# A two-layer hybrid model on one core: orders searched anew, some expert sums moved to VectorE

**Profiler page.** The page is one execution under the profiler, slowest core; times in us unless marked ns, Lnnn a source line. Parts: engine busy times, 40 slices in busy tenths (PEclk is TensorE's granted clock), DMA queues, the critical chain, the costliest instruction groups (busy, mean ns, idle before and its releaser), DMA issues.

```text
span 915.4 us, 14063 instructions
## 1 busy us (share of the span) xinstructions
PE 871.5 (95%) x5282; PEld 738.6 (81%) x5282; DVE 558.2 (61%) x935; ACT 396.8 (43%) x873; POOL 405.9 (44%) x287
## 2 busy tenths in 40 slices
PE   7999999989998999999999999997999889999997
PEld 5987887878777989998676788986998768788886
DVE  5687542688739983219698796896214849543332
ACT  6262346533572333335637435333333343544332
POOL 3553220088306865636354663785654513211111
PEclk9999999999999999999998899999999979999999
DMA  9400000011001100022110111110002211000000
GB/s 285 100 1 1 1 1 1 1 69 47 24 1 47 58 13 24 1 89 76 66 47 24 47 47 47 48 47 12 24 1 93 93 47 58 1 1 12 1 1 13
DMA packets 20712, 35.90 MB, mean 39 GB/s; under 512 B 3062, under 2 KB 9636, under 8 KB 20644
## 3 DMA queue, kind: packets, MB, share of 16 engines
q1 hardware_dynamic: 20644, 35.00, 11.6%
HBM read 21.36 MB, written 13.63 MB: 38 GB/s over the span
## 4 chain that ended last, share of the span: by engine, by line
PE 81%; DVE 13%; issue 3%; ACT 1%; POOL 1%; SPq 0%; DMA 0%; DVEq 0%; POOLq 0%; ACTq 0%
PE bank L1274 79%; DVE sh_buf L1796 2%; PE bank L1300 1%; DVE w_a L2019 1%; DVE states L2017 1%; DVE state L1920 1%; DVE backs L2000 1%; DVE state L1931 1%; DVE normed L1664 0%; POOL rstd L905 0%; ACT sh_buf L1097 0%; DVE low L1702 0%; DVE work L1914 0%; DVE stats L1647 0%; DMA w_a<-in_Wo 0%
## 5 line engine op out<-in xcount | busy, mean ns | idle before, releaser
L1796 DVE TENSOR_TENSOR sh_buf<-sh_buf,bank 128x512 f32<-128x512 f32 x256 | 172.9, 684 | 266.8 <-PE bank L1274 214.1
L1274 PEld LDWEIGHTS bank<-w_down,sh_buf 128*128 128x128 f32 x2048 | 275.4, 195 | 54.4 <-DVE sh_buf L1796 30.5
L1274 PE MATMUL bank<-w_down,sh_buf 128*128 128x128 f32 x2048 | 296.3, 283 | 20.1 <-DVE sh_buf L1796 19.6
L1097 ACT ACTIVATE sh_buf<-bank 128x512 f32<-128x512 f32 x256 | 152.5, 599 | 275.9 <-PE bank L1274 216.7
L1274 PE MATMUL bank<-z_hi,w_lo 128*128 128x512 f32 x512 | 231.1, 451 | 0.8 <-ACT z_hi L1077 0.8
L1274 PE MATMUL bank<-z_lo,w_hi 128*128 128x512 f32 x512 | 204.4, 399 | 0.0
L1274 PE MATMUL bank<-z_hi,w_hi 128*128 128x512 f32 x512 | 204.3, 399 | 0.0
L981 POOL TENSOR_TENSOR x<-x,y_weighted 128x512 f32<-128x512 f32 x63 | 86.8, 1377 | 226.4 <-ACT y_weighted L1211 214.1
L1274 PEld LDWEIGHTS bank<-z_lo,w_hi 128*128 128x128 f32 x512 | 97.6, 191 | 24.2 <-DVE z_lo L1807 1.4
L1274 PEld LDWEIGHTS bank<-z_hi,w_lo 128*128 128x128 f32 x512 | 99.2, 194 | 13.3 <-issue 3.7
L1274 PEld LDWEIGHTS bank<-z_hi,w_hi 128*128 128x128 f32 x512 | 99.0, 193 | 9.0
(11 more groups left out here) (225 smaller groups left out, 960.0 us busy)
## 6 DMA issues: line engine op xcount, KB each, us to landing
trans_spill<-state SPq DMA_DIRECT2D x16, 512.0 KB, 2.6
backs<-trans_spill SPq DMA_DIRECT2D x16, 512.0 KB, 3.3
backs<-keep_spill SPq DMA_DIRECT2D x4, 1024.0 KB, 5.6
x<-in_x SPq DMA_DIRECT2D x4, 256.0 KB, 5.5
backs<-in_w_gate SPq DMA_DIRECT2D x4, 256.0 KB, 5.3
backs<-in_w_up SPq DMA_DIRECT2D x4, 256.0 KB, 5.6
keep_spill<-rkv SPq DMA_DIRECT2D x4, 256.0 KB, 2.5
keep_spill<-low SPq DMA_DIRECT2D x4, 256.0 KB, 2.6
```

The source lines that it names most:

```text
L1097: act.activation(s_buf[:, m % 2, :], bank_of("gate", m)[:], ACT.Silu).then_inc(S["silu_done"], 1)
L1274: return pe.matmul(dst, lhs, rhs, start=start, stop=stop, **kw)
L1796: dve.tensor_tensor(h_buf[:, m % 4, :], s_buf[:, m % 2, :], bank_of("up", m)[:], ALU.mult).then_inc(S["h_done"], 1)
```

**Old kernel.**

- time, median of 3 runs: 919.16 us (919.03 to 919.55)
- the profiled execution's own time: 917.1 us
- its span: 915.4 us
- mean granted clock of TensorE: 0.975 of full speed
- TensorE matmul busy: 871.5 us (95%)
- VectorE busy: 558.2 us (61%)
- ScalarE busy: 396.8 us (43%)
- GpSimd busy: 405.9 us (44%)
- TensorE idle in the first 30 us: 6.5 us
- TensorE idle in the last 15.4 us: 4.8 us

**Task.**

```python
def _ffn_ref(x):                                   # E = 8 experts, F = 512
    router_probs = softmax(x @ w_router)
    gate_weights = softmax(x @ w_gating / 0.1)
    g = einsum('bsh,ehf->ebsf', x, w_gate)
    u = einsum('bsh,ehf->ebsf', x, w_up)
    expert_out = einsum('ebsf,efh->ebsh', silu(g) * u, w_down)
    cw = router_probs * gate_weights
    cw = cw / (sum(cw, -1) + 1e-9)
    return einsum('ebsh,bse->bsh', expert_out, cw)

x = x + _attn_a_ref(_layernorm(x))   # state = kv + decay * state over 1024 tokens, layernorm, Wo
x = x + _ffn_ref(_layernorm(x))
x = x + _attn_b_ref(_layernorm(x))   # per token and head (16 heads of 8): an 8x8 state,
                                     # state = d*state - kn (a*kn . state) + v rk; thin MLPs (153, 64 wide)
x = x + _ffn_ref(_layernorm(x))
return x
```

**Patch.**

- Products with fewer than 128 rows or output rows are padded with zeros to 128 (the gate's 64-wide pair, the bias row of 3, the rest of the output MLP of 26).
- `finish` is split into two halves, with a task each in VectorE's order.
- The copy of the first block's transposed input goes from ScalarE to VectorE (`in_z`).
- `ADDS` marks 17 of the 64 expert sums: they are weighted and added by VectorE from PSUM (`add_expert`) in place of ScalarE's `weigh` and GpSimd's `add`. Before, it was one.
- The planner's durations, its model of the throttle (`slowed`) and all leads are new, so the order on each engine is another. Of the step sums T2 and W2 of the recurrence, 23 are on TensorE as before, but others.
- The filler products ahead of the `wo` product go from 8 to 14.

```diff
-PE_SUMS = dict(T2=[0, 1, 1, 0, 1, 1, 0, 1, 1, 1, 1, 1, 1, 1, 1, 0], W2=[0, 1, 1, 1, 1, 0, 1, 1, 1, 1, 1, 1, 1, 1, 1, 0])
+PE_SUMS = dict(T2=[1, 0, 1, 1, 1, 1, 0, 1, 0, 1, 1, 1, 1, 1, 1, 1], W2=[1, 1, 0, 1, 1, 0, 1, 1, 0, 1, 0, 1, 1, 1, 1, 1])
+ADDS = [1, 0, 0, 0, 0, 0, 0, 1, 1, 0, 0, 0, 0, 0, 0, 0, 0, 0, 0, 0, 0, 0, 0, 1, 0, 0, 0, 0, 0, 0, 0, 0, 0, 1, 0, 0, 0, 0, 1, 0, 0, 0, 0, 1, 0, 0, 0, 1, 1, 0, 1, 0, 0, 1, 0, 1, 0, 1, 1, 1, 0, 1, 0, 1]
...
-CHUNK_TIME = 2.48
-WEIGHT = dict(pe=1.47, act=1.36, dve=1.31, pool=1.14, sp=1.36)
+CHUNK_TIME = 2.50
+WEIGHT = dict(pe=1.47, act=1.45, dve=1.35, pool=1.29, sp=1.64)
...
-NEAR = 0.19
+NEAR = 0.13
...
+def added(e):
+    return on("dve" if ADDS[e] else "pool", "add", e)
...
+        if ADDS[e]:
+            out.append(dve(("add", e), 1.1, on("pe", "down", FC * e + FC - 1, 1), on("dve", "combine", e // E), *before))
+        else:
+            out += [act(("weigh", e, 0), 0.63, on("pe", "down", FC * e + FC - 1, 1), on("dve", "combine", e // E), *before),
+                    act(("weigh", e, 1), 0.63, on("act", "weigh", e, 0)),
+                    pool(("add", e), 1.26, on("act", "weigh", e, 1), port=True)]
...
-    out = [dve(("finish", u), 2.8, on("dve", "W5", last), on("pool", "T4", last), on("pe", "tokA", BU * u + 1, G - 1), *after, port=True)]
+    out = [dve(("finish", u, 0), 1.3, on("pool", "T4", last), on("pe", "tokA", BU * u + 1, G - 1), *after, port=True),
+           dve(("finish", u, 1), 2.3, on("dve", "W5", last), on("dve", "finish", u, 0), port=True)]
...
+def slowed(busy, now):
+
+    if now < WARM:
+        return 0.0
+    share = 0.0
+    for back in (0.4, 1.3, 2.1, 3.0):
+        last = now - back
...
-            if begin > WARM and sum(min(b, begin) - max(a, begin - GATE) for a, b in self.busy) < GATE / 2:
-                time *= 1.75
...
+            more = time * slowed(self.busy, begin)
+            time += more
...
-        b_row = sb("b_row", 3, 2 * C, dtype=F32R)
-        ones3 = sb("ones3", 3, P, dtype=F32R)
+        b_row = sb("b_row", P, 2 * C, dtype=F32R)
+        ones_r = sb("ones_r", P, P, dtype=F32R)
...
-                keep_busy(bank_named[name], 8)
+                keep_busy(bank_named[name], 14)
...
-                m = (P, P, P, 96, P, LOW)[k]
+                m = 96 if k == 3 else P
...
-                mm(dst[:, 0:2 * C], ones3[:], b_row[:], start=False)
-                mm(dst[:, 2 * C:3 * C], hid[0:LOW, 5, tok], b_low[0:LOW, 2, :]).then_inc(S["tokB_full"], 1)
+                mm(dst[:, 0:2 * C], ones_r[:], b_row[:], start=False)
+                mm(dst[:, 2 * C:3 * C], hid[:, 5, tok], b_low[:, 2, :]).then_inc(S["tokB_full"], 1)
...
-                    ins = mm(dst[:, tok], out_hid[0:ER + 1, 1, tok], b_o2r[0:ER + 1, :], start=False)
+                    ins = mm(dst[:, tok], out_hid[:, 1, tok], b_o2r[:], start=False)
...
+            def in_z(q):
...
+                for b in range(B):
...
+                    ins = dve.tensor_copy(dst, src)
...
-            def add_last():
...
+            def add_expert(q, e):
+
+                eg, j = E * q + e, q % BLOCKS
+                dve.wait_ge(S["y_full"], eg + 1)
+                if eg >= 1:
+                    dve.wait_ge(S["x_added"], eg)
+                dve.wait_ge(S["cw_rdy"], q + 1)
                 for i in range(G):
...
+                    ins = dve.scalar_tensor_tensor(out=xt(j)[:, i, :], in0=bank_of("y", eg)[:, i * P:(i + 1) * P],
+                                                   scalar=cw[:, q % 2, i, e:e + 1], in1=xt(j)[:, i, :], op0=ALU.mult, op1=ALU.add)
```

More of the change, by code:

```diff
@@ L147, in experts @@
         after = (on("pe", "down", g - 1, 1),) if g else ()
-        out.append(pe(("down", g, 0), 0.41, on("dve", "hidden", g), *after, takes=((("y", e), on("act", "weigh", e, 1) if e < PASSES * E - 1 else on("dve", "add_last")),) if f == 0 else ()))
+        out.append(pe(("down", g, 0), 0.41, on("dve", "hidden", g), *after, takes=((("y", e), on("dve", "add", e) if ADDS[e] else on("act", "weigh", e, 1)),) if f == 0 else ()))
         out.append(pe(("down", g, 1), 0.41, on("pe", "down", g, 0)))
[L150 to L157, removed]
+    for e in range(PASSES * E):
+        before = ((added(e - 1),) if e else ()) + ((on("dve", "combine", e // E),) if e % E == 0 else ())
+        if ADDS[e]:
[4 more added lines that the diff above has]
+                    pool(("add", e), 1.26, on("act", "weigh", e, 1), port=True)]
     return out
@@ L177, in norm @@
             dve((k + "norm", n), norm, on("pool", k + "stats", n), on("dve", k + "centre", n), port=True),
[L178 removed]
+            pe((k + "z", n), 0.44, on("dve", k + "norm", n), *z_after, takes=(((k + "z", n), freer or copied(kind, n)),)),
             act((k + "z", n), z_act, on("pe", k + "z", n))]
@@ L185, in attn_a @@
     for q in range(BLOCKS):
-        out += norm("in", q, (on("sp", "x", 0),) + ((on("dve", "fold"),) if q == 0 else ()) if q < BU else (on("pe", "gate", 2),), 1.3)
+        out += norm("in", q, (on("sp", "x", 0),) + ((on("dve", "fold"),) if q == 0 else ()) if q < BU else (on("pe", "gate", 2),), 1.05)
+    out = [o for o in out if (o.engine, o.key) != ("act", ("in_z", 0))]
+    out.append(dve(("in_z", 0), 0.85, on("pe", "in_z", 0), on("act", "in_z", 1)))
     for s in range(UNITS * B):
         u = s // B
-        ready = tuple(on("act", "in_z", BU * u + k) for k in range(BU)) + (on("sp", "w_a"),)
+        ready = tuple(copied("in", BU * u + k) for k in range(BU)) + (on("sp", "w_a"),)
         order = (on("pe", "r", s - 1),) if s else ()
@@ L229, in ffn_input @@
                   act(("ffn_copy", q), 0.6, on("dve", "ffn_low", q)),
-                  pe(("route", q), 0.5, on("act", "ffn_copy", q), takes=((("route", q), on("dve", "combine", q)),)),
+                  pe(("route", q), 0.81, on("act", "ffn_copy", q), takes=((("route", q), on("dve", "combine", q)),)),
                   dve(("logits", q), 0.5, on("pe", "route", q), *((on("dve", "combine", q - 1),) if q else ())),
-                  act(("exp", q), 0.46, on("dve", "logits", q), table="exp"),
-                  dve(("combine", q), 1.75, on("act", "exp", q), *((on("act", "weigh", E * (q - 1) - 1, 1),) if q >= 2 else ()))]
+                  act(("exp", q), 0.32, on("dve", "logits", q), table="exp"),
+                  dve(("combine", q), 1.33, on("act", "exp", q), *((added(E * (q - 1) - 1),) if q >= 2 else ()))]
 def front(j):
@@ L246, in front @@
         z_after += tuple(on("pe", kind, j - 1, i) for kind in ("tokA", "tokB") for i in range(G))
-    out = norm("front", j, (on("pool", "add", E * (j + 1) - 1),), 0.9, z_after)
+    out = norm("front", j, (added(E * (j + 1) - 1),), 1.25, z_after)
     for k in range(6):
-        out += [pe(("front_hidden", j, k), 0.95, on("act", "front_z", j), *((on("pe", "front_hidden", j, k - 1),) if k else ()),
+        out += [pe(("front_hidden", j, k), 0.88, on("act", "front_z", j), *((on("pe", "front_hidden", j, k - 1),) if k else ()),
                    takes=((("hid", j, k), on("act", "front_hidden", j, k)),)),
@@ L337, in chain @@
     for half in range(2):
-        out += [pe(("starts", u, half), 1.87, on("act", "link", u, last_link(u)), *((on("pe", "starts", u, 0),) if half else ()),
+        out += [pe(("starts", u, half), 1.01, on("act", "link", u, last_link(u)), *((on("pe", "starts", u, 0),) if half else ()),
                    takes=((("starts", u, half), on("act", "starts", u, half)),)),
-                act(("starts", u, half), 1.18, on("pe", "starts", u, half), *((on("act", "starts", u, 0),) if half else ()))]
+                act(("starts", u, half), 1.06, on("pe", "starts", u, half), *((on("act", "starts", u, 0),) if half else ()))]
     if u + 1 < UNITS:
-        out.append(dve(("restart", u + 1), 1.6, on("dve", "finish", u), on("sp", "spill", last), on("sp", "keepB", BU * u + 1)))
+        out.append(dve(("restart", u + 1), 1.75, on("dve", "finish", u, 1), on("sp", "spill", last), on("sp", "keepB", BU * u + 1)))
     return out
@@ L357, in back @@
                 dve(("y1", j, i), SUM, on("pool", "through", j, i), *((on("dve", "y1", j, i - 1),) if i else ()))]
-    out += norm("back", j, (on("dve", "y1", j, G - 1),), 1.25, stats=3.15, norm=2.95, port=True)
-    return out + [pe(("back_hidden", j), 1.87, on("act", "back_z", j),
+    out += norm("back", j, (on("dve", "y1", j, G - 1),), 1.1, stats=2.75, norm=2.6, port=True)
+    return out + [pe(("back_hidden", j), 1.92, on("act", "back_z", j),
                      takes=((("o_hid", j, 0), on("act", "back_hidden", j)), (("o_hid", j, 1), on("act", "back_hidden", j)))),
                   act(("back_hidden", j), 1.4, on("pe", "back_hidden", j), table="gelu"),
-                  pe(("back_out", j), 1.87, on("act", "back_hidden", j), takes=((("back_out", j), on("dve", "back_add", j)),)),
+                  pe(("back_out", j), 1.78, on("act", "back_hidden", j), takes=((("back_out", j), on("dve", "back_add", j)),)),
```

(83 more changed lines are left out.)

71 lines of the change are left out of this document (36 added, 35 removed).

**After the run.** Faster: a run takes 3.2% less time than it did.

| | before | after |
|---|---|---|
| time, median | 919.36 us (919.03 to 919.66, 4 runs) | 890.24 us (889.1 to 891.76, 4 runs) |
| ratio | | 0.9684, 95% interval 0.9667 to 0.9702 |
| span of the profiled execution | 915.4 us | 887.4 us |
| mean granted clock | 0.975 | 0.994 |

What follows compares the result with a forecast made beforehand. TensorE was taken to bound the kernel, busy 871.5 of 915.4 us; opening and tail (1 us), two-part finish (1 to 2), new order (6) and clock (2) made 919.2 - 10 = 909 us, range 897 to 920.

Steps and rivals of the forecast that it cites:

- the sum: Whole kernel: opening and tail 1 us, two-part finish 1 to 2, new order 6, clock 2, together 10 us off.
- the padded products move as many columns as before: TensorE: its own work hardly changes, so the gain must come out of the clusters of idle time.
- A fifth of the 32 us of idle time: TensorE's idle time between opening and tail: the new order wins back a fifth of it, 6 us.
- The clock: TensorE's granted clock, down to 0.89 or 0.96 in the idle clusters: 2 us gained along with the new order.
- three prices: Sixteen moved expert adds: some 22 us off GpSimd, 24 us off ScalarE, 18 us put on VectorE.
- Those late in the kernel: Eight moved adds in the last two of eight passes, where TensorE has no gap: worth nothing.
- The reason given: Last two passes: VectorE is busy in 8.8 of 30 us and TensorE has no gap.
- the early ones: Other eight moved adds: load an already late VectorE, but placed in its idle time let other engines' work come earlier.
- The rival of the forecast: VectorE's order: eight adds ahead of awaited hidden products each add 1.1 us, 919 + 9 = 928 us; slower: 0.17.
- The opening and the two-part finish: Opening (6.5 us idle) and tail (4.8 us) give perhaps 1 us, the two-part finish 1 to 2 us over two units.

**Why the prediction was wrong.**

Forecast were 909 us, in a range of 897 to 920 us; the kernel takes 890.24 us, 0.9684 of the time before. The direction was right, the size was not, and the largest single part was not in the sum at all.

**The main cause.** TensorE's own work became shorter. With the padding alone, in the old order, the kernel took 908.2 us against 918.7 us; with the new order kept and the thin products put back it took 905.65 us instead of 890.24 us. So the padding makes 10.5 to 15.4 us of the 29 us, depending on the order. The rest, 14 to 18 us, is the new order with its small parts and the moved adds together. These work as a pair: the adds moved in the old order gave nothing (909.6 against 908.2 us), and in the new order, without the adds, the padded kernel took 899.8 us. Without the padding the change would have come out at 905.65 us, 13 us under the kernel before on the same chip where the sum had 10, and inside the range. So it is the padding that carried the time out of it. That the rest came near was partly luck, since it came by the clock and hardly out of the idle time that the sum was built on: with the new order and the moved adds but thin products, idle time was 41.0 us instead of 43.9 us, and the clock's shortfall (span times one less the mean granted clock) 8.1 us instead of 22.9 us.

**The step that failed: "the padded products move as many columns as before", so TensorE's work hardly changes.** The columns are as many, but the pace is not. Eight products that alternate between 128 and 26 rows took 3.23 us from the first start to the next product's; padded to 128 rows they take 1.79 us, and with the thin ones merely grouped behind the others 2.07 us. So in this burst it is the change of the row count that costs, and it is recorded as busy time: the profile before showed 0.0 us idle ahead of these products. Four such bursts make 5.8 us. The low-rank products, groups of 128, 3 and 64 rows, give more: a group took 1.35 us and takes 0.77 us padded, some 9 us over 16 groups (an estimate). Outside of idle time and of the clock's shortfall TensorE's span went from 848.6 to 836.6 us. This could have been seen before: in the timeline of the kernel before, starts were 0.41 us apart in the burst and 0.22 us in the down products close by, which use all rows.

The Trainium skill, in "TensorE: Matmul & The Clock Gate", section "Why this matters for your kernels", says that a single product of 32 rows takes as long as one of 128. The trace agrees to a tenth: with the products grouped, eight instructions of 26 rows took 1.08 us and the eight of 128 rows ahead of them 0.99 us.

**"A fifth of the 32 us of idle time": not found.** Idle time is 45.5 us, 43.9 us before. What the new order did is to keep it there while TensorE got faster. In the old order the padding raised it to 56.1 us: TensorE was 13.7 us ahead near 500 us (some 8 us of it by the clock of these two executions) and then waited 9.25 us for a hidden product. VectorE had four operations of the recurrence ahead of it; they now fell beside GpSimd's products and took 9.1 us instead of 3.2 us. A bound on the gain that is read off the idle time holds only while the bounding engine's own work stays as it is.

**The clock: 2 us forecast, several times as much found.** The shortfall fell from 22.9 to 5.3 us in the profiled runs; over all runs the mean clock was 0.979 before (13 runs) and 0.991 after (4 runs), some 11 us by these means. Not all of it is time won, since TensorE is also waiting at such places. The padding by itself hardly moved it: 0.981 in the old order, within the runs' spread of before. Each single fall depends on the run: in the trace before the clock fell behind a burst of thin products without any idle time, to 0.50 of full speed (1.2 of 2.4 GHz) between 495 and 500 us; with the padding in the old order it stayed at 1.00 there and fell during the new wait of 9.25 us instead. The new order without padding and moved adds has 0.986, with the adds moved 0.9885, with both 0.991. So the clock came back with the new order first, as the forecast had it in kind. At half clock successive gate products start 0.42 us apart, at full clock 0.23 us. That TensorE's activity is what releases its clock stands in the Trainium skill, in "TensorE: Matmul & The Clock Gate", Part 1. The fall during the wait of 9.25 us agrees with it; the fall with TensorE recorded as busy throughout stays unexplained here.

**The moved adds.** Two of their three prices were right: 23.0 us off GpSimd (forecast 22) and 18.0 us on VectorE (forecast 18), by busy time. The 24 us off ScalarE were 18.7: the sum multiplied the mean of 370 ns by the count, but successive records overlap, and the group's busy time was 72.9 us for 252, 0.29 us each. Those late in the kernel were forecast to be worth nothing. The trace agrees: with all 16 put back, by the starts of the same products, TensorE was 10.8 us behind the kernel after at about 737 us, and 11.3 us behind at the last product, with eight of the moved adds behind that point. The reason given was read off too little, though: the 8.8 of 30 us that VectorE is busy is the last stretch, and between 750 and 780 us of the trace before it was busy for 25.7 us.

Putting all of them back in the new order cost 9.6 us, so the early ones count for more than allowed for. One place shows how: an expert's add, waiting for ScalarE, stood ahead of a GpSimd product that the recurrence's last step needed (4.9 us from the step before it to that product instead of 2.4 us), and TensorE waited 2.5 us for the finish of the unit behind it. In the two executions profiled, most of the rest shows as a lower clock, and it was not traced to a cause. Nor is it shown how much of the 9.6 us is the adds' own worth and how much the price of disturbing a searched order, since moving the adds in the old order won nothing. The rival of the forecast, that VectorE's adds stand ahead of hidden products and cost 9 us, did not come true: in the old order with the padding TensorE waited 27.8 us for them with the adds moved and 30.6 us without, and the time rose by 1.5 us.

**The opening and the two-part finish** were put at 2 to 3 us. In the first 30 us TensorE is idle for 30.00 - 25.04 = 5.0 us instead of 6.5 us; the transposes of the finish waited 4.6 us for VectorE before and don't wait now. Neither was run alone, so what they are worth in time stays open, as does the old order with the moved adds and no padding.

**What to carry to other kernels.**

Look at the distance between the starts of the bounding engine's instructions, not only at its idle time: here products that alternated between row counts ran at about half the pace and showed as busy. Pad them with zeros to one shape, or group them by shape, before searching an order. A faster bounding engine calls for a new order: in the old order the padding was worth 10.5 us instead of 15.4 us, with TensorE's idle time up from 43.9 to 56.1 us. And a gain from moving work between engines belongs to the order that it was moved in.

**What the runs showed of the hardware that was not expected.**

- Changing between 128 and 26 rows from product to product about doubled the spacing: 0.41 us per pair of instructions against 0.22 us (each of these fp32 products is two instructions in the trace). At each change the weight load started together with its product (490.60 us); with equal row counts it started 0.11 us ahead (434.47 and 434.58 us). The bursts and groups padded with zeros took less time, not more.
- The granted clock fell to half between 495 and 500 us although TensorE was recorded as busy for 5.00 of 5.00 us there and in each of the two stretches ahead. What set off this fall isn't shown.
- Four VectorE operations took 9.1 us beside an unbroken row of GpSimd products and 3.2 us when GpSimd was idle for most of their time; a copy of 128 x 128 elements took 2.36 us instead of 0.23 us, about as long as the GpSimd product of 2.67 us that ran at the time. The Trainium skill, in "SBUF — State Buffer", section "SBUF: two separate sides", says that the two engines share a pair of SBUF ports as a lock that one of them holds for a whole instruction. The trace agrees: each of the four lasted until about the end of a GpSimd product.
